# One projection in every step, the turned x reloaded by quarters, and two moves on VectorE, in the attention of a decoder layer

## The diff under test

The step in which a projection runs is now the same for all: projection q runs in step q - 6. Before, in step 4 of a batch two ran and in step 9 none. Slots 0 to 3 hold its four pieces, in place of two pieces in each of slots 0 to 3. The last projection of a batch counts each quarter of xT that it has read, and the next batch's quarters are loaded one by one; the first projection of a batch goes by halves of the rows, and waits for two quarters at a time. SyncE issues the reload at the head of its step 10 in place of near the end of step 9, and lays the cross keys at the head of step 3. VectorE's statistics for a turn of rows go from slot 1 to slot 2, behind the low half of the cross probabilities (slot 3 for the first rows of a batch's cross-attention), and the splitting of the context goes from step 13 into steps 12 to 15. ScalarE makes the high half of the second query projection at once.

```diff
--- before.py
+++ after.py
@@ -163,7 +163,8 @@
         row_loaded = [sem(f"row_loaded{i}") for i in range(2)]
         late_loaded = [sem(f"late_loaded{i}") for i in range(2)]
         turned_stored = sem("turned_stored")
-        turned_loaded = sem("turned_loaded")
+        turned_loaded = [sem(f"turned_loaded{i}") for i in range(4)]
+        x_used = sem("x_used")
...
@@ -231,22 +232,16 @@
 
 
 
-        KINDS_AT = {0: (6,), 1: (7,), 2: (8,), 3: (9,), 4: (10, 11), 5: (12,), 6: (13,), 7: (14,), 8: (15,)}
-
-        def kinds_in(s):
-            b, i = divmod(s, NP)
-            if i >= NP + FROM:
-                return [NP * (b + 1) + i - NP - FROM] if b + 1 < B else []
-            return [NP * b + q for q in KINDS_AT.get(i, ())] if 0 <= b < B else []
-
-
-        def kinds_out(s, k):
-            before, now = kinds_in(s - 1), kinds_in(s)
-            return {0: before[-1:], 3: now[:1] if len(now) == 2 else []}.get(k, [])
+        def kind_in(s):
+            return s - FROM if 0 <= s - FROM < NP * B else None
+
+
+        def kind_out(s, k):
+            return kind_in(s - 1) if k == 0 else None
...
-                if 0 <= u < NU and s == PAIRS * u - (2 if u % UNITS < 2 else 3):
+                if 0 <= u < NU and s == PAIRS * u - 2:
...
-            return PROJ_BANK + (1 - kinds_in(s)[0] % 2 if kinds_in(s) else 0)
+            return PROJ_BANK + 1 - s % 2
...
             def load_turned(b):
                 sp.wait_ge(turned_stored, 16 * TURNED_BY[b])
-                sp.wait_ge(proj_done, NP * b)
                 for i in range(QT):
+                    if i < QT - 1:
+                        sp.wait_ge(x_used, (QT - 1) * (b - 1) + i + 1)
+                    else:
+                        sp.wait_ge(proj_done, NP * b)
                     sp.dma_start(xT[:, i, :, :, :].rearrange("p a c n -> p (a c n)"), dram["xT"][b % 2, i, :, :])\
-                        .then_inc(turned_loaded, 16)
+                        .then_inc(turned_loaded[i], 16)
...
+                if crosses and i == 3:
+                    lay_keys(b - 1)
+                if i == 10 and 0 <= b < B - 1:
+                    load_turned(b + 1)
...
-                for q in kinds_out(s, 0):
-                    if q % 4 < 3:
-                        store_nat(q)
+                q = kind_out(s, 0)
+                if q is not None and q % 4 < 3:
+                    store_nat(q)
                 if i % 4 == 0 and u < NU:
                     stack_rows(u, 0)
                     stack_rows(u, 1)
                 if i % 4 == 1 and u < NU:
                     stack_rows(u, 2)
-                for q in kinds_out(s, 3):
-                    if q % 4 < 3:
-                        store_nat(q)
                 if i % 4 == 1 and 2 <= u:
                     store_x1(u - 2)
                 if i % 4 == 2 and 2 <= u < NU:
                     load_x(u)
                 if crosses and i % 4 == 1:
                     load_x1(b - 1, i // 4)
-                if crosses and i == 3:
-                    lay_keys(b - 1)
                 if crosses and i == 4:
                     lay_values(b - 1)
-                if i == 9 and 0 <= b < B - 1:
-                    load_turned(b + 1)
                 if i == 10 and 0 <= b < B:
                     load_context(b)
 
@@ -657,10 +652,21 @@
                     if q == 0:
                         pe.wait_ge(ln_low, 2 * QT)
                     elif q % NP == 0:
-                        pe.wait_ge(turned_loaded, 16 * QT * b)
+                        for i in range(2):
+                            pe.wait_ge(turned_loaded[i], 16 * b)
                     if q >= 2:
                         pe.wait_ge(*kind_read(q - 2))
-                if kind < 3:
+                if q % NP == 0 and b > 0:
+
+                    first, rows = QT // 2 * (piece // 2), slice(2 * P * (piece // 2), 2 * P * (piece // 2 + 1))
+                    if piece == 2:
+                        for i in range(2, QT):
+                            pe.wait_ge(turned_loaded[i], 16 * b)
+                    for c in range(CT // 2 * (piece % 2), CT // 2 * (piece % 2 + 1)):
+                        for m, (w, half) in enumerate(((t.w_h, 0), (t.w_h, 1), (t.w_l, 0))):
+                            mm = nc.tensor.matmul(dst[:, rows], w[:, c, cols], xT[:, first:first + 2, half, c, :],
+                                                  start=(c == 0 and m == 0), stop=(c == CT - 1 and m == 2))
+                elif kind < 3:
                     for c in (2 * piece, 2 * piece + 1):
                         if b == 0 and kind == 0:
                             pe.wait_ge(w_low, 4 * g + piece + 1)
@@ -673,6 +679,8 @@
                         for m, (w, half) in enumerate(((t.w_h, 0), (t.w_h, 1), (t.w_l, 0))):
                             mm = nc.tensor.matmul(dst[:, rows], xT[:, piece, half, c, :], w[:, c, cols],
                                                   start=(c == 0 and m == 0), stop=(c == CT - 1 and m == 2))
+                    if q % NP == NP - 1 and piece < 3:
+                        mm.then_inc(x_used, 1)
...
-                kinds = kinds_in(s)
-                pieces = [(q, piece) for q in kinds for piece in range(4)]
-                each = len(kinds)
...
-                        done = [q for r in range(FROM, s) for q in kinds_in(r) if PROJ_BANK + q % 2 == turn_bank(s)][-1]
-                        ln_turn(at, k // 2, turn_bank(s), (kind_read(done),))
+                        ln_turn(at, k // 2, turn_bank(s), (kind_read(min(s - 1 - FROM, NP * B - 1 - (s + 1) % 2)),))
...
-                    for q, piece in pieces[each * k:each * k + each]:
-                        project(q, piece)
+                    if kind_in(s) is not None and k < 4:
+                        project(kind_in(s), k)
...
@@ -963,11 +967,16 @@
+                    if late is not None:
+                        nat_part(late)
+                    late = kind_out(s, k)
...
+                        proj_part(late)
+                        if late % 4 == 2:
+                            nat_part(late)
+                            late = None
...
@@ -1016,21 +1025,26 @@
                 nc.vector.scalar_tensor_tensor(t.w_l[cols], w_raw[n % 4], W_SCALE, t.w_h[cols],
                                                ALU.mult, ALU.subtract).then_inc(w_low, 1)
 
...
+            def cut_context(c, part):
+                if part == 0:
+                    dve.wait_ge(ctx_loaded, 16 * 6 * (c + 1))
+                    if c >= 1:
+                        dve.wait_ge(kx_laid, 16 * 8 * c)
+                    nc.vector.tensor_scalar(k_raw[:, :, :], k_raw[:, :, :], CROSS_SCALE, None, ALU.mult)\
+                        .then_inc(ctx_scaled, 1)
+                if part == 1:
+                    if c >= 1:
+                        dve.wait_ge(vx_laid, 16 * 4 * c)
+                    nc.vector.tensor_copy(v_cut[:, 0, :, :], v_raw[:, :, :]).then_inc(ctx_high, 1)
+                    dve.wait_ge(ctx_scaled, c + 1)
+                    nc.vector.tensor_copy(k_cut[:, 0, :, :], k_raw[:, :, :]).then_inc(ctx_high, 1)
+                if part == 2:
+                    dve.wait_ge(ctx_high, 2 * c + 2)
+                    nc.vector.tensor_tensor(k_cut[:, 1, :, :], k_raw[:, :, :], k_cut[:, 0, :, :], ALU.subtract)\
+                        .then_inc(ctx_low, 1)
+                if part == 3:
+                    nc.vector.tensor_tensor(v_cut[:, 1, :, :], v_raw[:, :, :], v_cut[:, 0, :, :], ALU.subtract)\
+                        .then_inc(ctx_low, 1)
 
             def ln_stats(at, row):
                 s = at % 4
...
@@ -1177,7 +1191,7 @@
                             x_low_part(y, T_BANK + XT_OF, px_h, px_l)
                     if turn_in(s) and k in (2, 4):
                         ln_low_part(LN_AT[turn_in(s)], k // 2 - 1, turn_bank(s), x1T if turn_in(s)[0] == "first" else x2T)
-                    if turn_in(s + 1) and k == 1:
+                    if turn_in(s + 1) and k == (3 if turn_in(s + 1)[0] == "cross" and turn_in(s + 1)[2] == 0 else 2):
                         turn_stats(turn_in(s + 1))
                     if turn_in(s + 1) and k == 4:
                         ln_normal(LN_AT[turn_in(s + 1)], turn_row(turn_in(s + 1)))
@@ -1185,8 +1199,8 @@
                     x_out(y, XO_BANK)
                 if s % 2 == 1 and 0 <= s + 1 < NS:
                     row_maxima((s + 1) // 2)
-                if i == 13 and 0 <= b < B:
-                    cut_context(b)
+                if 12 <= i < 16 and 0 <= b < B:
+                    cut_context(b, i - 12)
 
             def row_normal(i):
                 row = xn[:, i, :] if i < 2 else x_row[:, i - 2, :]
```

More of the change, by code:

```diff
@@ L952, in step @@
                 x, y = cross_in(s), crossed(s - 1 - X_LAG, s)
-                late = []
+                late = None
                 for k in range(CHUNKS):
@@ L965, in step @@
                         high_part(f)
[L966 to L970, removed]
+                    if late is not None:
+                        nat_part(late)
```

(14 more changed lines are left out.)

## What the kernel has to compute

```python
q = (x @ Wq.T + bq); k = (x @ Wk.T + bk); v = (x @ Wv.T + bv)
scores = jnp.where(causal, einsum('bgkqd,bkld->bgkql', q, k) * SCALE, -inf)
out = einsum('bgkql,bkld->bgkqd', softmax(scores), v)
...
x = x + _L0_attn_ref(_layernorm(x), Wq, bq, Wk, bk, Wv, bv)
x = x + _L0_xattn_ref(_layernorm(x), ctx_1024, ctx_1024, 0, mask)
x = x + _L0_ffn_ref(_layernorm(x), gate_q, gate_absmax, up_q, up_absmax, down_q, down_absmax)
```

## The kernel as it stood

| what | value |
|---|---|
| median of three runs | 2859.84 us (2858.97 to 2860.97) |
| the profiled execution | 2857.48 us |
| its span | 2855.5 us |
| its mean granted TensorE clock | 0.958 |
| TensorE matmul busy | 2603.0 us (91%) |
| VectorE busy | 2070.3 us (73%) |
| ScalarE busy | 1572.5 us (55%) |
| GpSimd busy | 1233.5 us (43%) |

### Profiler output for the unedited kernel

One profiled execution on the slowest core, in us unless ns is written; L12 is line 12 of the kernel. 1 busy time (PEld: TensorE's weight loads), 2 busy tenths in 40 slices (PEclk: granted clock), 3 DMA queues, 4 the chain that ended last, 5 costly groups with the idle time before them and its releaser, 6 DMA issues.

```text
span 2855.5 us, 52508 instructions
## 1 busy us (share of the span) xinstructions
PE 2603.0 (91%) x18464; PEld 1395.8 (49%) x18464; DVE 2070.3 (73%) x2844; ACT 1572.5 (55%) x2794; POOL 1233.5 (43%) x1068
## 2 busy tenths in 40 slices
PE   5989989889986518899999999999999999999999
PEld 3656666666665414344444444444444444444444
DVE  6556667567676657987868778787887878788773
ACT  3456555556565257664747456474655647465550
POOL 2356566566577323433425243342434324243340
PEclk9999999989998759999999999999999999999999
DMA  5342433332231150211112111121211111121112
GB/s 188 92 140 88 118 108 94 96 112 68 82 101 62 34 180 24 66 52 45 59 42 69 37 52 52 44 60 43 66 37 56 54 44 60 37 66 37 59 33 118
DMA packets 153267, 205.32 MB, mean 72 GB/s; under 512 B 34160, under 2 KB 85872, under 8 KB 153072
## 3 DMA queue, kind: packets, MB, share of 16 engines
q1 hardware_dynamic: 153072, 202.97, 22.8%
HBM read 157.16 MB, written 44.04 MB: 70 GB/s over the span
## 4 chain that ended last, share of the span: by engine, by line
PE 59%; DVE 2%; issue 1%; ACT 1%; DMA 1%; POOL 0%; SPq 0%; DVEq 0%; ACTq 0%; POOLq 0%
PE f_bank L1487 39%; PE f_down L1507 20%; DVE line L1611 1%; DMA codes<-in_codes 1%; DVE f_stats L1625 0%; DVE fT_l L1638 0%; ACT f_xn L1547 0%; ACT line L1536 0%; ACT fT_h L1555 0%; PE f_down L1469 0%; DVE w L1617 0%; ACT line L1533 0%; DVE h L1647 0%; DVE y L1652 0%; DVE f_mean_var L1628 0%
## 5 line engine op out<-in xcount | busy, mean ns | idle before, releaser
L1611 DVE TENSOR_TENSOR line<-line 128x512 f32<-128x512 f32 x1008 | 924.0, 967 | 44.4 <-issue 29.4
L1536 ACT ACTIVATE line<-codes 128x512 f32<-128x512 int32 x1008 | 591.2, 620 | 383.6 <-DVE line L1611 285.5
L1487 PE MATMUL f_bank<-fT_h,up_h 128*128 128x512 f16 x1792 | 680.2, 380 | 3.7 <-DVE fT_l L1638 2.4
L1487 PE MATMUL f_bank<-fT_l,up_h 128*128 128x512 f16 x1792 | 680.2, 380 | 0.0
L1487 PE MATMUL f_bank<-fT_h,up_l 128*128 128x512 f16 x1792 | 680.2, 380 | 0.0
L537 POOL TENSOR_TENSOR p_l<-p,p_h 128x512 f16<-128x512 f32 x320 | 372.0, 1171 | 304.1 <-ACT p_h L941 303.6
L1652 DVE SCALAR_TENSOR_TENSOR y<-f_down,y 128x1024 f32<-128x1024 f32 x224 | 274.4, 1225 | 190.5 <-PE f_down L1507 190.5
L1101 DVE TENSOR_REDUCE block_max<-bank 128x4 f32<-128x512 f32 x320 | 218.6, 686 | 220.2 <-PE bank L696 218.0
L933 ACT ACTIVATE p<-bank 128x512 f32<-128x512 f32 x320 | 191.1, 597 | 332.1 <-PE bank L725 329.8
L1417 POOL TENSOR_TENSOR up_l<-w,up_h 128x512 f16<-128x512 f32 x112 | 145.2, 1297 | 526.2 <-ACT up_h L1541 526.2
L1412 POOL TENSOR_TENSOR w<-w,scales 128x512 f32<-128x512 f32 x168 | 263.9, 1571 | 229.0 <-DVE w L1617 229.0
(11 more groups left out here) (153 smaller groups left out, 4247.8 us busy)
## 6 DMA issues: line engine op xcount, KB each, us to landing
codes<-in_codes SPq DMA_DIRECT2D x168, 256.0 KB, 3.0
scales<-in_scales SPq DMA_DIRECT2D x336, 128.0 KB, 2.9
nat_parts<-nat SPq DMA_DIRECT2D x48, 256.0 KB, 2.0
q_rows<-nat_parts SPq DMA_DIRECT2D x96, 128.0 KB, 3.1
x_unit<-in_x SPq DMA_DIRECT2D x64, 128.0 KB, 2.7
x<-x_unit SPq DMA_DIRECT2D x64, 128.0 KB, 2.4
y<-x SPq DMA_DIRECT2D x4, 2048.0 KB, 11.8
out<-y SPq DMA_DIRECT2D x16, 512.0 KB, 2.6
```

Of the source, the lines that this page charges most:

```text
L1487: mm = nc.tensor.matmul(bank[(GATE, UP)[kind] + n % 2][:, :], w[:, chunk, kind, P * c:P * c + P], x[:, c, cols], start=(m == 0), stop=(m = ...
L1536: op = nc.scalar.activation(line[:, m, :], codes[:, slot, :], ACT.Copy, scale=slope, bias=intercept)
L1611: nc.vector.tensor_tensor(line[:, n + 2, :], line[:, n, :], line[:, n + 2, :], ALU.max)\
```

## Timing with the edit

New time over old: 0.9778, so faster.

| | before | after |
|---|---|---|
| median | 2859.62 us | 2797.72 us |
| lowest to highest of four | 2858.97 to 2860.97 | 2792.90 to 2799.68 |
| span of the profiled execution | 2855.5 us | 2794.3 us |
| its mean granted clock | 0.958 | 0.965 |
| TensorE busy | 2603.0 us | 2581.9 us |

The ratio is 0.9778 (95% interval 0.9763 to 0.9792): 62 us less.

A forecast was written before the change was run, and what follows sets the result against it. TensorE was taken to set the pace in the attention stage; terms of -12, -13, -4, -5, +1 and -1 us summed to -34, taken as -30: 2830 us, 8 in 10 between 2806 and 2852.

The forecast's parts named there:

- the stage is bound by TensorE: Attention stage: TensorE sets the pace, nearly always busy; what the stage gains or loses reaches the end in full.
- the clock: Steps 9 and 10 of the attention stage: a better filled step 9 should lose less clock, -4 us.
- Moving VectorE's statistics behind px_l: Steps ahead of a turn of rows: some 18 TensorE waits for px_l each shrink by about 0.7 us, -12 us.
- Moving one projection from each step 4 into step 9: Each of four batches: step 4 about 5 us shorter, step 9 1.5 to 2 longer, -13 us in all.
- The reload: First projection of a batch: first two quarter loads can start inside step 9, less what SyncE's order eats, -5 us.
- the first projection by halves: Projections in the attention stage: the 256-column matmuls of three projections cost about +1 us.
- The splitting of the context in four steps: VectorE in the attention stage: context's operations spread over four steps give -1 us.
- The strongest way to a slower end: Step 9 and reload: SyncE waits for query rows, reload late in three batches, TensorE's clock drops: 2870 us; slower 0.05.

## Review

### Why the prediction had the direction right and the size wrong

The forecast was 30 us less, 2830 us; 62 us less came (2859.6 to 2797.7). The main cause of the 62 us is that TensorE stands idle less and, because of that, also runs less at its lower clock. Over the 63 steps of the attention stage its idle time went from 95.9 to 54.2 us, which is 42 us. The time in which it worked at 1.2 GHz went from 79.4 to 36.5 us, and half of that difference is 21 us. Its work at full speed hardly changed (678.7 and 676.8 us). The two moves on VectorE alone gave 30 us (2831.9 us), the projections with the reload and SyncE's order alone 36 (2825.4 us).

- That the stage is bound by TensorE, and that its gain reaches the end, was right: TensorE's work at full speed differs by 1.9 us, and the steps' 65 us come out as 61 in the profile's span and 62 in the median.
- The step that failed is the clock. The forecast put 4 us on it, all in steps 9 and 10, and priced every other wait at its idle time alone. The gain from the clock was 21 us. In steps 9 and 10 it was 5, about as forecast (TensorE worked 24.7 us at the lower clock in them before, 14.3 after); the other 16 us lay in steps for which the forecast put nothing, 6 of them in the four steps 2. Short waits were followed by lower clock too: two steps with the same wait of 1.9 us took 13.4 us with full clock and 15.1 us where it fell for 3.4 us. When matmuls whose result nobody reads filled such waits in the kernel before, it became 12 us faster, though px_l was ready no sooner.
- Moving VectorE's statistics behind px_l (the low half of the cross probabilities, for which TensorE waits) was put at -12 us and measured -25 alone (2837.2 us). The mechanism was right. The forecast had 18 waits shrink by 0.7 us; the waits for px_l shrank by 24 us in all and 11 of them came back at other waits, so that the idle time fell by 13 us and the near hit of the -12 is in part luck. The clock came on top, with 7 us in that kernel's profile.
- Moving one projection from each step 4 into step 9 was put at -13 us: 5 less in each step 4, up to 2 more in each step 9. The 5 us, for which the forecast had no row, were right: apart from idle time and clock, the four steps 4 lost 21.4 us and the four steps 9 gained 21.2, 5.3 each. But the steps 4 became 26 us shorter, with their waits and lower clock; the steps 9, with 15.4 us of idle time and some lower clock before, only 2.6 us longer; and the four steps 5, on which the forecast put nothing, 10 us shorter. TensorE was idle in the steps 5 for 6.8 us before, 3.2 of them until VectorE had read the bank of the late second projection; that is 0 now.
- The reload was put at -5 us, on the ground that the first two quarters start inside step 9. This was wrong in its sign and its reason. With only the start by quarters taken back the time is the same (2798.0 us). SyncE comes to the reload behind step 9's stores and issues all four quarters together, from 0.5 us before to 1.0 us after TensorE has ended step 9, where the kernel before did it 3 to 4 us ahead of that end. TensorE's wait rose, from 14.0 to 18.2 us. The forecast noted that SyncE's order would eat part of the gain, and then kept 5 us of it.
- What the forecast counted as a cost of 1 us, the first projection by halves, cost almost nothing (its 256-column matmuls followed each other every 109 ns, those of 512 columns every 216) and saves 9 to 10 us of waiting: in the changed kernel the second quarter landed 3.3, 4.1 and 2.5 us ahead of the last. With the halves, the start by quarters, the early cross keys and the early high half of the queries all taken back, the kernel took 2824.9 us, 27 more, and the wait for the reload was 31.0 us. The start by quarters and the keys' place, each taken back alone, changed nothing that the runs can tell (2798.0 and 2797.2 us). Of the 27 us, 12 lie in step 10, where the reload is waited for, and 8.6 in step 4, where TensorE waited 4.8 us for the cross keys and had 6.8 us of lower clock; the rest is spread, 5 us of it in step 2. The halves weren't taken back alone, so their share is read from the landings and not from a run.
- The splitting of the context in four steps was put at -1 us and measured -4 with an interval that touches zero. On top of the statistics the steps 14 took 9 us less, in sum, and the kernel 5 (2837.2 to 2831.9 us). Its share stays between 0 and 9 us.
- A cost was left out as well: step 6 of the first batch takes 14.6 us in place of 10.7, since TensorE now waits 2.8 us in it for query rows (0.4 before), and 3.4 us of lower clock follow. The other kernels with one projection in every step have this wait too.
- The strongest way to a slower end (a late reload and a clock that drops behind it) is what the kernel without those four side parts shows, in part: its steps 10 took 14 us more than those of the kernel with the two moves on VectorE alone, which eats most of what steps 4 and 5 gave. It was still faster than before, by 37 us.

### What to carry to other kernels

On an engine whose clock answers to its idle time, price a wait by its idle time and by half of the lower clock under which the engine then works; where the trace has the same step with and without such a stretch, the difference is the price. When work is moved from a full step into an empty one, look at what used the empty step as slack: here it hid a reload, and letting the first consumer start on half of the data took back 9 to 10 us of the wait. An earlier release of a buffer brings nothing if the queue that issues its reload is in order and stands behind something else.

### What the runs showed of the hardware

A wait of under 2 us can be enough for TensorE to go to 1.2 GHz, but the same wait isn't always: waits of 1.9 us in the same step of two batches had 3.4 us of lower clock behind one and none behind the other, and a step with waits of 2.3 and 2.1 us had none either. In a wait of 4.1 us the lower clock began inside the wait and lasted 6.8 us. And matmuls with no use, 14 of 240 columns ahead of each of 16 waits, made a kernel 12 us faster by keeping the clock up.
